# An attention-like product and a feed-forward layer: the first batch's preparation in another order, and its first gate chunk multiplied by tiles of z

## The diff under test

The first batch's preparation is ordered anew on every engine: tiles 0 and 1 of x are scaled before tiles 2 and 3, products stand earlier in TensorE's order, two tiles of W2 are loaded ahead of x's tiles 2 and 3, and GpSimd rather than VectorE makes z's tile 2. The first gate chunk of batch 0 becomes four groups of 24 matmuls of 128 columns, one for each tile of z, three of them called before the gate phase; its W3 half goes to a free bank, ps_x. At the end of the kernel the last output tile is computed, added and stored as two halves of 256 columns. In the batches between, some output additions and products stand elsewhere in the order.

```diff
-    FIRST_DOWN_MAIN = ((), (1, 3, 5, 7, 9, 11, 13, 15), (1, 3, 5, 7), ())
+    FIRST_DOWN_MAIN = ((), (1, 3, 5, 7, 9, 11, 13, 15), (1, 3, 7, 9), ())
     FIRST_DOWN_SIDE = ((), (8, 10, 12, 14), (), ())
     DOWN_MAIN = ((1, 4, 7, 10), (), (), ())
...
+                    if b == 0 and i == 2:
+                        load_w2(0)
+                        load_w2(1)
                     if b == 1:
...
-                for i in range(TI):
+                for i in range(TI if b + 1 < NB else TI - 1):
                     store(b, i)
+            for s in range(2):
+                sp.wait_ge(*((out_ready, NB * TI) if s else (half_out, 1)))
+                half = slice(s * (D // 2), (s + 1) * (D // 2))
+                sp.dma_start(out_rows[NB * S - P:NB * S, half], x_tile(NB - 1, TI - 1)[:, half]).then_inc(y_out[TI - 1], 16)
...
+            def first_chunk(i):
+
+                pe.wait_ge(zt_stored, i + 1)
+                pe.wait_ge(zlo_stored, i + 1)
+                if i == 0:
+                    pe.wait_ge(side_scaled, KC)
+                    pe.wait_ge(g_used, main_before(1))
+                for w, bank, done in ((0, ps_g, gate_ready), (1, ps_x, up_ready)):
+                    if i == 0:
+                        pe.wait_ge(w13_in[slot(0, w)], 16)
+                    n = 0
+                    for c in range(KC):
+                        for wt, z in ((c, c), (c, KC + c), (KC + c, c)):
+                            last = nc.tensor.matmul(bank[:, 0, i * P:(i + 1) * P], w13[:, w, wt, 0:P],
+                                                    zt[:, z, i * P:(i + 1) * P], start=n == 0, stop=n == 3 * KC - 1)
+                            n += 1
+                    if i == TI - 1:
+                        last.then_inc(done, 1)
...
                 if b:
                 if b == 0:
-                    pe.wait_ge(zt_stored, TI)
-                    pe.wait_ge(zlo_stored, TI)
-                    pe.wait_ge(side_scaled, KC)
+                    first_chunk(TI - 1)
                     pe.wait_ge(w2_placed, LATE)
                     pe.wait_ge(late_placed, HC - LATE)
-                    pe.wait_ge(g_used, main_before(1))
-                for j in range(HC):
+                for j in range(0 if b else 1, HC):
...
+            def last_tile():
+
+                pe.wait_ge(out_ready, NB * TI - 2)
+                for s, done in ((0, half_ready), (1, down_ready)):
+                    n = 0
+                    for c in range(HC):
+                        at = c * S + (TI - 1) * P
+                        for ht, k in ((h_hi, 0), (h_hi, 1), (h_lo, 0)):
+                            last = nc.tensor.matmul((ps_d[:, 1, 0:D // 2], ps_g[:, 0, 0:D // 2])[s], ht[:, at:at + P],
+                                                    cols(w2s_f16, (2 * c + k) * D + s * (D // 2), D // 2),
+                                                    start=n == 0, stop=n == 3 * HC - 1)
+                            n += 1
+                    last.then_inc(done, 1)
+
             pe.wait_ge(const_in, 32)
             pe.wait_ge(camax_done, TI)
...
+                if t >= HC - 2:
+                    product(0, t - HC + 2)
...
+            for f in range(6, 9):
+                fold_w2(f)
             turn_first_z(1)
-            fold_w2(11)
-            fold_w2(12)
-            fold_w2(13)
+            for f in range(9, 12):
+                fold_w2(f)
             turn_first_z(2)
-            fold_w2(14)
-            fold_w2(15)
+            for f in range(12, HC):
+                fold_w2(f)
+                if f >= HC - 2:
+                    first_chunk(f - HC + 2)
             turn_first_z(3)
+            first_chunk(2)
                 down_phase(b)
+            last_tile()
...
+            place_w2(0)
             high_w13(0)
-            place_w2(0)
...
             place_w2(9)
+            high_first_z(2)
             place_w2(10)
-            store_first_z(1)
             place_w2(11)
-            high_first_z(2)
             high_first_z(3)
+            store_first_z(2)
             norm_w13(2, junk_first)
-            store_first_z(2)
             store_first_z(3)
             high_w13(2)
...
-            def first_z(i, low):
+            def first_z(i):
                 k = i % 2
                 pool.wait_ge(rootz_done, i + 1)
+                if i >= 2:
+                    pool.wait_ge(first_zlo, i - 1)
                 nc.gpsimd.tensor_scalar(zb[:, k, :], x_tile(0, i), mv2[:, i, 0:1], rs2[:, i:i + 1], ALU.subtract,
                                         ALU.mult).then_inc(first_zs, 1)
-                if low:
-                    pool.wait_ge(first_zs, i + 1)
...
             root_z(0, 0)
             add_side(0, 0)
             add_side(0, 1)
-            first_z(0, True)
             add_side(0, 2)
             root_z(0, 1)
             add_side(0, 3)
+            first_z(0)
             root_z(0, 2)
-            first_z(1, True)
+            first_z(1)
             root_z(0, 3)
+            first_z(2)
...
+            def last_first_z():
+                i = TI - 1
+
+                dve.wait_ge(side_added, KC)
+                nc.vector.tensor_scalar(mb[:, 0, :], x_tile(0, i), mv2[:, i, 0:1], rs2[:, i:i + 1], ALU.subtract,
                                         ALU.mult).then_inc(last_zs, 1)
+
+            def last_low_z():
+                dve.wait_ge(zhi_done, TI)
+                dve.wait_ge(last_zs, 1)
+                nc.vector.tensor_tensor(z_hl[:, 1, D:2 * D], mb[:, 0, :], z_hl[:, 1, 0:D], ALU.subtract).then_inc(last_zlo, 1)
...
                 nc.vector.scalar_tensor_tensor(out=ps_d[:, k, :], in0=hid[:, k, :], scalar=cols(hid_sc, j, 1),
-                                               in1=ps_u[:, k, :], op0=ALU.mult, op1=ALU.mult).then_inc(hid_done, 1)
+                                               in1=ps_u[:, k, :] if n else ps_x[:, 0, :], op0=ALU.mult,
+                                               op1=ALU.mult).then_inc(hid_done, 1)
...
+            def store_last():
+                for s, bank, ready, done in ((0, ps_d[:, 1, :], half_ready, half_out), (1, ps_g[:, 0, :], down_ready, out_ready)):
+                    dve.wait_ge(ready, 1 if s == 0 else NB * TI)
+                    y = x_tile(NB - 1, TI - 1)[:, s * (D // 2):(s + 1) * (D // 2)]
+                    nc.vector.scalar_tensor_tensor(out=y, in0=bank[:, 0:D // 2], scalar=outmul[:, 0:1], in1=y,
+                                                   op0=ALU.mult, op1=ALU.add).then_inc(done, 1)
...
+            x_max(0, 0)
+            x_max(0, 1)
+            x_scales(0, 0, 2)
             context_unit(0, 3)
-            for i in range(TI):
-                x_max(0, i)
-            x_scales(0, 0, TI)
             x_unit(0, 0)
             x_unit(0, 1)
+            x_max(0, 2)
+            x_max(0, 3)
+            x_scales(0, 2, 2)
             x_unit(0, 2)
+            x_unit(0, 3)
             block_scales()
-            x_unit(0, 3)
-            scales_w13(0)
-            for g in range(4):
+            for g in range(12):
                 add_product(0, g)
-            y_stats(0, 0)
-            for g in range(4, 8):
-                add_product(0, g)
+                if g == 0:
+                    scales_w13(0)
+                if g in (3, 7):
+                    y_stats(0, g // 4)
                 if g == 5:
                     z_offset(0, 0)
-            y_stats(0, 1)
+            z_offset(0, 1)
+            y_stats(0, 2)
+            y_stats(0, 3)
             low_w13(0)
             scales_w13(1)
-            for g in range(8, 12):
-                add_product(0, g)
-                if g == 9:
-                    z_offset(0, 1)
-                    y_stats(0, 2)
-            y_stats(0, 3)
+            z_offset(0, 2)
+            z_offset(0, 3)
+            last_first_z()
             store_low_z(0)
-            z_offset(0, 2)
-            last_first_z(2)
             low_w13(1)
-            z_offset(0, 3)
-            low_z(0, 2)
             store_low_z(1)
+            last_low_z()
             place_late(LATE)
-            last_first_z(3)
+            store_low_z(2)
             place_late(LATE + 1)
-            low_z(0, 3)
-            store_low_z(2)
+            scales_w13(2)
             place_late(LATE + 2)
             place_late(LATE + 3)
             store_low_z(3)
-            scales_w13(2)
...
+                if g == 8:
+                    y_stats(1, 2)
                 if g == 9:
                     z_offset(1, 1)
+                    store(0, 1)
...
-                    if b + 2 < NB:
-                        for i in range(TI):
-                            context_max(b + 2, i)
-                for i in range(TI):
+                store(b, 0)
+                if b + 2 < NB:
+                    for i in range(TI):
+                        context_max(b + 2, i)
+                for i in range(1, TI if after else TI - 1):
                     store(b, i)
...
```

(121 more changed lines are left out.)

## The program it belongs to

```python
x = x + einsum('emk,enk->emn', quant(layernorm(x)), quant(ctx))    # blocks of 128, to fp8 and back
z = layernorm(x)
hidden = silu(z @ W1.T) * (z @ W3.T)
x = x + fwht(hidden) @ W2.T
```

## The kernel as it stood

| | |
|---|---|
| median of three runs | 594.35 us (593.23 to 594.72) |
| the profiled execution | 592.47 us, span 590.7 us |
| TensorE busy | 560.6 us (95%) |
| VectorE busy | 353.1 us (60%) |
| ScalarE busy | 208.8 us (35%) |
| GpSimd busy | 116.0 us (20%) |
| TensorE busy from 45 to 60 us | 10.66 of 15 us |
| DMA share from 45 to 60 us | 0.98 |
| VectorE busy from 45 to 60 us | 13.10 of 15 us |
| first matmul of the first gate phase | 71.92 us |

### Its profile

One profiled execution on the slowest core, in us unless ns is written; L12 is line 12 of the kernel. 1 busy time (PEld: TensorE's weight loads), 2 busy tenths in 40 slices (PEclk: granted clock), 3 DMA queues, 4 the chain that ended last, 5 costly groups with the idle time before them and its releaser, 6 DMA issues.

```text
span 590.7 us, 7209 instructions
## 1 busy us (share of the span) xinstructions
PE 560.6 (95%) x2570; PEld 256.3 (43%) x2570; DVE 353.1 (60%) x822; ACT 208.8 (35%) x386; POOL 116.0 (20%) x105
## 2 busy tenths in 40 slices
PE   2886899999999999999999999999999999999997
PEld 1462344443333444444444444444444444444443
DVE  6888889889898467876752187867740122222101
ACT  1786777987645122332230012332130122222000
POOL 1666323213014034420000053410000000000000
PEclk9999999999999999999999999999999999999999
DMA  8899589998401331310012210100031000000000
GB/s 284 217 321 327 105 197 196 210 203 179 115 13 33 90 98 28 89 20 0 1 36 72 76 49 18 28 10 1 1 72 53 18 1 1 1 1 1 19 18 36
DMA packets 85171, 47.82 MB, mean 81 GB/s; under 512 B 65680, under 2 KB 72080, under 8 KB 84880
## 3 DMA queue, kind: packets, MB, share of 16 engines
q1 hardware_dynamic: 78944, 44.22, 29.8%
q10 hardware_dynamic: 6192, 3.15, 1.9%
HBM read 24.28 MB, written 7.34 MB: 54 GB/s over the span
## 4 chain that ended last, share of the span: by engine, by line
PE 72%; DVE 11%; DMA 5%; ACT 4%; issue 3%; SPq 2%; POOL 2%; ACTq 0%; POOLq 0%; DVEq 0%
PE ps_d L546 24%; PE ps_g L494 22%; PE ps_u L494 21%; DVE wn L1073 3%; DMA ring<-in_L_ffn_W_dram 2%; PE ps_x L474 2%; DVE x_sb L1007 1%; DMA qt_x<-qb 1%; DMA w<-in_L_ffn_W_dram 1%; SPq L301 1%; DVE h_lo L1093 1%; PE ps_g L409 1%; DVE ps_d L1086 1%; PE ps_u L439 1%; PE ps_d L400 1%
## 5 line engine op out<-in xcount | busy, mean ns | idle before, releaser
L494 PE MATMUL ps_g<-zt,w 128*128 128x512 f16 x768 | 176.2, 379 | 2.0 <-DMA w<-wn 1.0
L494 PE MATMUL ps_u<-zt,w 128*128 128x512 f16 x768 | 176.2, 379 | 0.8 <-DMA w<-wn 0.7
L546 PE MATMUL ps_d<-w2s,h_hi 128*128 128x512 f16 x512 | 152.3, 379 | 2.1 <-DVE x_sb L1133 1.3
L494 PEld LDWEIGHTS ps_g<-zt,w 128*128 128x128 f16 x768 | 74.8, 98 | 93.2 <-DMA w<-wn 2.6
L494 PEld LDWEIGHTS ps_u<-zt,w 128*128 128x128 f16 x768 | 74.8, 98 | 92.3 <-DMA w<-wn 2.3
L546 PE MATMUL ps_d<-w2s,h_lo 128*128 128x512 f16 x256 | 97.0, 379 | 0.0
L736 ACT CAST h_hi<-ps_d 128x512 f16<-128x512 f32 x64 | 37.3, 583 | 153.7 <-DVE ps_d L1086 153.6
L1086 DVE SCALAR_TENSOR_TENSOR ps_d<-hid,hid_sc,ps_u 128x512 f32<-128x512 f32 x64 | 48.1, 752 | 72.0 <-PE ps_u L494 59.4
L729 ACT ACTIVATE hid<-ps_g,silu_sc 128x512 f32<-128x512 f32 x64 | 43.7, 683 | 97.0 <-PE ps_g L494 97.0
L546 PEld LDWEIGHTS ps_d<-w2s,h_hi 128*128 128x128 f16 x512 | 49.3, 98 | 64.3 <-issue 5.2
L839 POOL TENSOR_TENSOR zb<-zb,mb 128x512 f32<-128x512 f32 x28 | 37.0, 1321 | 148.3 <-DVE mb L951 141.1
(11 more groups left out here) (114 smaller groups left out, 409.0 us busy)
## 6 DMA issues: line engine op xcount, KB each, us to landing
ring<-in_L_ffn_W_dram SPq DMA_DIRECT2D x32, 256.0 KB, 3.2
ctx_sb<-in_ctx_dram SPq DMA_DIRECT2D x16, 256.0 KB, 4.0
x_sb<-in_x_dram SPq DMA_DIRECT2D x16, 256.0 KB, 3.9
w<-in_L_ffn_W_dram SPq DMA_DIRECT2D x16, 256.0 KB, 6.6
out_dram<-x_sb SPq DMA_DIRECT2D x16, 256.0 KB, 2.0
w_mixed_dram<-w2s ACTq DMA_DIRECT2D x2, 1024.0 KB, 7.4
w_mixed_dram<-h_hi ACTq DMA_DIRECT2D x1, 1024.0 KB, 8.2
h_lo<-w_mixed_dram SPq DMA_DIRECT2D x1, 1024.0 KB, 7.6
```

The lines of the kernel that those rows point to most:

```text
L494: last = nc.tensor.matmul(bank, w13[:, w, wt, j * P:(j + 1) * P], zt[:, z, :], start=n == 0, stop=n == 3 * KC - 1)
L546: last = nc.tensor.matmul(ps_d[:, i % 2, :], ht[:, at:at + P], cols(w2s_f16, (2 * c + s) * D, D), start=n == 0, stop=n == 3 * HC - 1)
```

## Timing with the edit

The edit cost 2.3% of the run time.

The changed kernel takes 607.53 us (median of four runs, 605.94 to 609.73), against 594.11 us before (593.23 to 594.72): a ratio of 1.0227 with a 95% interval of 1.0196 to 1.0258, slower. The two profiled executions lie at the far ends of their runs (span 590.7 us before, 607.9 us after), so they stand 17.2 us apart where the medians stand 13.4 us apart.

The account below looks back on a forecast made before the run. It held that no engine alone paces the opening 72 us, where work is handed round. Gains of 4.5 us there and 0.5 us at the end took 594.35 us to 589.3 us, range 585.0 to 593.5.

Parts of the forecast that it names:

- Scaling x tiles 0 and 1 first: In the opening, scaling these tiles before the others was to return about 3 us of GpSimd's idle time.
- GpSimd's 4.07 us wait: In the opening, GpSimd stands idle 4.07 us for VectorE before rounding the first tile of x.
- The 7.16 us: In the opening, the time the prediction gave from rounding the first x tile to its transposed tile landing.
- VectorE's queue: In the opening, was to decide the pace after GpSimd's gain, losing about 1.2 us of work and 1 us of waits.
- A piece of 24 small matmuls: In the first gate chunk, 24 matmuls of 128 columns were to take about 1.4 us on TensorE.
- 3.8 us: Of the first gate chunk's 5.2 us, the part said to leave TensorE's path by moving ahead of z's last tile.
- VectorE's start: In the first gate phase, VectorE's weight residuals, 2.78 us a pair, set the chain, so its start carries on, not TensorE's.
- The halved last tile: At the kernel's end, halving the last output tile was to shorten the 0.75 us addition and its store by 0.5 us.
- The moved stores and products between batches: Between batches, the stores and products given new places in the order were counted as no gain.
- The rival named: Before the gate phase, VectorE waits for GpSimd's third z tile or late folded weights: about 597 us; slower was given 0.08.

## Afterwards

### Why the prediction was wrong

It forecast 589.3 us (585.0 to 593.5), faster; the kernel took 607.53 us, 13.4 us slower than before.

**The main cause.** The new orders of calls put one tile's work in front of work that other engines were waiting for, so the first batch's four z tiles came late and one after the other. With four of these orders put back (the first two products behind W2's mixing, the last two ahead of z tile 0, VectorE's scaling order, GpSimd's first z tile ahead of its last two side additions) the kernel took 598.37 us, 9.2 us less; with VectorE's copy of z tile 0 put ahead of the last tile's offset as well it took 596.09 us. So undoing five orders brought back about 11.4 of the 13.4 us; for the fifth the trace shows 1.8 us, and the intervals of the last two kernels just overlap. No single one does: against 607.53 us, the two orders on TensorE undone gave 3.3 and 4.8 us one at a time and 3.9 us together, VectorE's undone gave 5.1 us. GpSimd's was undone only together with the others. Part of the price of the waits is TensorE's clock: from 60 to 75 us the granted clock was 0.77 and from 75 to 88 us 0.74, against 0.98 and 1.00 before, and the six fold matmuls behind the third wait took 5.34 us, where the kernel with only the last two products put back ran the same six in 2.88 us at 1.00.

**Scaling x tiles 0 and 1 first was to return 3 us of GpSimd's 4.07 us wait: this step failed.** GpSimd now waited 2.98 us ahead of the last ctx tile and 1.32 us ahead of the third x tile, 4.30 us in all. The first x tile was rounded only 0.76 us earlier (28.73 against 29.49 us), and the last ctx tile 3.4 us later, because the maxima of x went ahead of it. SyncE's transposition of the first x tile stands behind that of the last ctx tile and three loads: it was issued at 34.07 instead of 32.21 us, and took 8.18 us to land instead of 4.8 us (why it took longer is not shown). The 7.16 us that the prediction set behind the first tile's rounding belong to the third x tile, counted from its issue. The first product, which the prediction did not follow on TensorE, was called inside W2's mixing and waited 6.46 us there; with VectorE's old order alone it waited 1.41 us.

**VectorE's queue was to decide from there, with 2.2 us less work and waiting in it: this step failed too.** It priced the work that moved to GpSimd and not the new place of GpSimd's first z tile, behind all four side additions. That tile's low part was done at 64.86 us, against 54.18 us before. TensorE waited 6.75 us for it with two products behind it, and VectorE 6.93 us for those; VectorE was busy 6.50 us of the 15 from 60 to 75 us, against 13.18 before.

**A piece of 24 small matmuls was priced at about 1.4 us: right, 1.34 us. That 3.8 us would leave TensorE's path by it failed.** With the pieces as the only change to the kernel before, chunk 1 started 1.1 us sooner behind z tile 0, VectorE's residual (low float16 part) of chunk 2's weights 2.2 us later, and the kernel took 598.09 us, a ratio of 1.0059; in its profiled execution some 2 us of the loss arose ahead of z tile 0, in calls that it shares with the kernel before. Called behind the last transposition the same pieces gave 595.18 us (1.0029): no gain either.

**That VectorE's start and not TensorE's carries through the first gate phase was right,** and it carried the loss on: from the residual of chunk 2's weights to the first down phase ten kernels took 84.7 to 86.8 us, with chunk 1 anywhere from 76.92 to 92.49 us. That it is the residual and not chunk 1 is seen in the kernel before and its two variants with pieces; in the other seven the two start 1.5 us apart. The residual came 18.1 us later in the changed kernel's profiled execution (91.02 against 72.89 us), the gate phase behind it took 2.1 us more, and the stretch from the down phase to the end took back 3.1 us.

**The halved last tile was to give 0.5 us: right, 0.65 us.** From the end of the last matmul to the end of the span it was 3.36 us (590.7 less 587.34) and is 2.71 us (607.9 less 605.19).

**The moved stores and products between batches were counted as nothing: too low.** Before, TensorE waited 1.3 us there for a product's bank and 1.3 us for an output addition; neither wait is left. From the down phase to the end the changed kernel is 3.1 us shorter (430.1 against 433.2 us), of which the tail is 0.65 us.

**The rival named was a wait of VectorE for GpSimd's third z tile or for late folded weights, at 597 us.** The family was right, new fixed orders that turn into waits. The first long waits were TensorE's, for an x tile and for z tile 0; a wait of the named kind came behind them, 5.57 us of VectorE for ScalarE's high part of the last z tile, which stands on ScalarE behind copies of folded weights (VectorE's longest such wait before was 1.00 us). 597 us was 10.5 us too low.

What stays open: with the five orders undone the kernel is still 2.3 us slower than the one before, though the stretch from the down phase to the end is 3.3 us shorter; its residual of chunk 2's weights comes at 77.75 us against 72.89 us. The two pieces ahead of the last z tile, which cost something in the kernel before, are still in that kernel; putting them behind it there was not tried. GpSimd's third z tile, the earlier loads of W2 and the later statistics on VectorE were not undone alone either. Why the pieces cost 0.3% even behind the last transposition is not settled: from the residual to the down phase each of the nine kernels with pieces took 0.8 to 2.1 us longer than the one without.

On queues, the Trainium skill, page "PSUM — Partial Sum Buffer", section "Engine vs sequencer instructions", says that the queues of ScalarE, VectorE and GpSimd are strictly first in, first out and that matmuls start and complete in program order. The trace agrees: with the last two products called ahead of z tile 0 instead of behind it, nothing else changed, they ran at 56.79 and 58.64 us instead of 65.32 and 67.45 us.

### What to carry to other kernels

In a hand-ordered prologue, price a new order by following one tile around all engines: for each moved call, ask which engine waits for the call that is now behind it, and when its own input arrives. A call that may wait goes behind everything that another engine needs, even where that call's own engine has idle time to fill; splitting work to fill waits helps only if the pieces do not stand ahead of such a call. Find the step from which the rest takes a nearly constant time (here a weight residual on VectorE) and forecast that step, not the start of the matmuls.

### What the runs showed of the hardware that was not expected

TensorE's granted clock took back a whole gain: the changed kernel with both pairs of products put back (the first two behind W2's mixing, the last two ahead of z tile 0) reached z tile 1 2.4 us ahead of the one with the last pair put back alone, then ran six 512-column fold matmuls at 1061 ns each and a clock of 0.50 where the other ran them at 592 ns and 1.00. The waits ahead were the same in both (4.85 and 2.88 us against 4.87 and 2.88 us), so the rows do not show why the one fell and the other did not. On the clock, the Trainium skill, page "TensorE: Matmul & The Clock Gate", section "What's actually happening", says that throttled is the default state and that activity releases it. The trace agrees in kind: in the changed kernel the clock is 0.77 from 60 to 75 us, where TensorE waited 6.75 and 4.66 us, 0.74 from 75 to 88 us, right behind these waits, and 1.00 in the stretches from 88 to 591 us, in each of which TensorE is busy nine tenths of the time or more (75.81 of 83 us in the least busy).

Calls that are the same in two kernels ran 2.0 us apart: z tile 0 was turned at 56.26 us in the kernel before with the pieces and at 54.23 us without them, though the pieces come later, with a clock of 0.87 and 1.00 from 20 to 45 us. The chain of the later one runs through a load of the weights (W1 and W3) that took 7.49 us to land, against 6.1 us: ScalarE, in program order, waited for it ahead of a copy for W2's mixing, and the last mixing began at 39.08 instead of 37.84 us. Why the load took longer is not shown.
